# Attention with routed experts on one core: value products in runs of 32, with a probability ring of five groups

### What is the reference?

```python
# x: (2, 2048, 128) f32, 8 heads, key width 16, value width 128 per head; 8 experts, top 2
def attn(x):
    xn = (x - mean) * rsqrt(var + eps) * gamma + beta
    q = (xn @ Wq + bq)   # (B, H, S, 16)
    k = (xn @ Wk + bk)   # (B, H, S, 16)
    v = (xn @ Wv + bv)   # (B, H, S, 128)
    p = softmax(q @ k.T / sqrt(16))
    att = p @ v
    return att.reshape(S, B, D, H).sum(-1).reshape(B, S, D)
x = x + attn(layernorm(x))
# every token: two experts of eight, 128 -> 512 -> 128, silu gate, weighted sum
x = x + ffn(layernorm(x))
```

### What was edited?

A call of `value_products` makes the products of eight steps (four key blocks, 32 matmuls) where it made those of four steps (two key blocks, 16 matmuls), and there are half as many calls. The step at which it runs is again two behind the scores. The ring of probabilities has five groups of four steps, where it had three. The tile `final` is gone: the pieces of the final sum lie in groups 2 to 4 of the ring, which are free by then, and in the buffer of the attention sums.

```diff
-PROBS = 3
+PROBS = 5
+PV_STEPS = 8
...
-    final = sb("final", [P, 6, 8 * D])
...
-    spare = probs[:, 2].rearrange("p a b -> p (a b)")
-    chosen = ([final[:, i] for i in range(4)],
-              [spare[:, 0:8 * D], spare[:, 8 * D:16 * D], final[:, 4], final[:, 5]])
+    spare = probs[:, 2:5].rearrange("p a b c -> p (a b c)")
+    final = [spare[:, 8 * D * i:8 * D * i + 8 * D] for i in range(4)]
+    chosen = (final, [spare[:, 32 * D:40 * D], spare[:, 40 * D:48 * D], o_sb[:, 0].rearrange("p a b -> p (a b)"),
+                      o_sb[:, 1].rearrange("p a b -> p (a b)")])
...
         def value_products(g):
 
-            u, h = g // 8, g // 16
+            first = PV_STEPS * g
+            u, h = first // UNIT, first // (2 * UNIT)
             if g == 0:
                 pe.wait_ge(S["zero_done"], 2)
-            if g % 8 == 0 and u > 0:
+            if first % UNIT == 0 and u > 0:
                 pe.wait_ge(o_done, u)
-            pe.wait_ge(probs_done, 4 * g + 4)
-            for half in range(2):
-                t = 2 * (g % 8) + half
+            pe.wait_ge(probs_done, first + PV_STEPS)
+            for s in range(first, first + PV_STEPS, 2):
+                t, of = s % UNIT // 2, s // 4 % PROBS
                 for c in range(4):
                     last = nc.tensor.matmul(ps_o[VW * c:VW * c + VC, 0:256], vh[:, h // HEADS, h % HEADS, t, :],
-                                            probs[:, g % PROBS, 2 * half + c // 2, 256 * (c % 2):256 * (c % 2) + 256],
+                                            probs[:, of, s % 4 + c // 2, 256 * (c % 2):256 * (c % 2) + 256],
                                             start=(t == 0), stop=(t == KEYB - 1), tile_position=(0, VW * c))
             last.then_inc(pv_done, 1)
...
-            if s >= 3 + LAG and (s - 3 - LAG) % 4 == 0 and (s - 3 - LAG) // 4 < STEPS // 4:
-                value_products((s - 3 - LAG) // 4)
+            last = s - LAG
+            if last > 0 and last % PV_STEPS == PV_STEPS - 1 and last < STEPS:
+                value_products(last // PV_STEPS)
...
             if j == 0 and g >= PROBS:
-                act.wait_ge(pv_done, g - PROBS + 1)
+                act.wait_ge(pv_done, 4 * (g - PROBS) // PV_STEPS + 1)
...
-            act.wait_ge(pv_done, 8 * u + 8)
+            act.wait_ge(pv_done, (u + 1) * UNIT // PV_STEPS)
```

More of the change, by code:

```diff
@@ L617, in _ @@
             load_block(b)
-        sp.wait_ge(pv_done, STEPS // 4)
+        sp.wait_ge(pv_done, STEPS // PV_STEPS)
         for i in range(2):
@@ L632, in _ @@
             sp.wait_ge(sum_done, 2 * i + 2)
-            sp.dma_start(out_rows[:, 8 * D * i:8 * D * i + 8 * D], final[:, i]).then_inc(out_landed, 16)
+            sp.dma_start(out_rows[:, 8 * D * i:8 * D * i + 8 * D], final[i]).then_inc(out_landed, 16)
         sp.wait_ge(out_landed, 64)
@@ L1257, in _ @@
             dve.wait_ge(y_landed[i], 32)
-            tt(final[:, i], final[:, i], chosen[1][i], ALU.add).then_inc(sum_done, 1)
+            tt(final[i], final[i], chosen[1][i], ALU.add).then_inc(sum_done, 1)
             dve.wait_ge(sum_done, 2 * i + 1)
-            tt(final[:, i], final[:, i], base[:, 8 * D * i:8 * D * i + 8 * D], ALU.add).then_inc(sum_done, 1)
+            tt(final[i], final[i], base[:, 8 * D * i:8 * D * i + 8 * D], ALU.add).then_inc(sum_done, 1)
     @block.gpsimd
```

### What did one profiled run look like?

How to read it: one execution, slowest core, us unless ns; L and a number is a source line. 1 busy time by engine, 2 the same in 40 slices (tenths; PEclk the granted TensorE clock), 3 DMA queues, 4 the chain that set the end, 5 groups by cost and what they waited for, 6 DMA issues and landing times. The chain is left out here.

```text
span 1139.6 us, 21424 instructions
## 1 busy us (share of the span) xinstructions
PE 1040.6 (91%) x7511; PEld 484.9 (43%) x7511; DVE 954.1 (84%) x2227; ACT 721.1 (63%) x1357; POOL 288.8 (25%) x323
## 2 busy tenths in 40 slices
PE   4597999999999999999999999999998899999990
PEld 3312334333333333333333333333333677777770
DVE  8896888989898899889999889999943777777873
ACT  3704777677677767767766776776677556666660
POOL 4746760020020011002002000200200354444442
PEclk9957999999999999999999999999999999999995
DMA  4576761220111122032012202200222568666646
GB/s 119 150 235 201 257 205 64 78 67 2 59 68 47 30 82 62 2 105 49 20 29 92 53 22 84 66 2 1 98 68 98 161 199 292 222 220 214 215 129 237
DMA packets 74118, 125.46 MB, mean 110 GB/s; under 512 B 18835, under 2 KB 46299, under 8 KB 70939
## 3 DMA queue, kind: packets, MB, share of 16 engines
q1 hardware_dynamic: 62091, 93.62, 26.2%
q0 software_dynamic: 10368, 29.24, 7.4%
q10 hardware_dynamic: 1552, 1.23, 0.3%
HBM read 72.30 MB, written 50.76 MB: 108 GB/s over the span
## 5 line engine op out<-in xcount | busy, mean ns | idle before, releaser
L921 DVE TENSOR_REDUCE blockmax<-bank 128x1 f32<-128x512 f32 x1024 | 647.1, 682 | 71.0 <-PE bank L653 71.0
L829 ACT ACTIVATE probs<-bank 128x512 f32<-128x512 f32 x1024 | 537.2, 602 | 263.5 <-PE bank L670 262.5
L653 PE MATMUL bank<-k_st,q_st 96*128 96x512 bf16 x1024 | 401.9, 393 | 21.2 <-DVE blockmax L921 15.9
L670 PE MATMUL bank<-q_st,k_st 99*128 99x512 bf16 x1024 | 388.2, 383 | 11.0 <-DMA q_st<-m_parts 8.0
L685 PE MATMUL bank<-probs,vh 128*17 128x256 f32 x4096 | 270.9, 382 | 3.4 <-ACT probs L829 1.0
L670 PEld LDWEIGHTS bank<-q_st,k_st 99*128 99x128 bf16 x1024 | 99.8, 98 | 196.9 <-ACT probs L829 90.9
L653 PEld LDWEIGHTS bank<-k_st,q_st 96*128 96x128 bf16 x1024 | 100.2, 98 | 181.9 <-DVE blockmax L921 123.9
L685 PEld LDWEIGHTS bank<-probs,vh 128*17 128x17 f32 x4096 | 94.3, 96 | 138.4 <-ACT probs L829 68.1
L1314 POOL DMA_INDIRECT y_scratch<-y_row,to_row x92 | 99.7, 1084 | 127.9 <-DVE y_row L1214 101.4
L1295 POOL TENSOR_TENSOR x_res<-att,x_in 128x512 f32<-128x512 f32 x8 | 10.2, 1272 | 440.8 <-DVE att L974 440.8
L1304 POOL DMA_INDIRECT sorted_scratch<-x_row,slot_i x64 | 62.9, 983 | 162.5 <-DVE slot_i L1064 145.1
(11 more groups left out here) (177 smaller groups left out, 757.6 us busy)
## 6 DMA issues: line engine op xcount, KB each, us to landing
w_sb<-w_scratch SPq DMA_DIRECT2D x23, 1024.0 KB, 6.7
sorted_scratch<-blank SPq DMA_DIRECT2D x8, 2112.0 KB, 7.2
w_scratch<-w_hl POOLq DMA_DIRECT2D x24, 512.0 KB, 3.8
w_sb<-w_scratch SPq DMA_DIRECT2D x23, 512.0 KB, 3.7
w_raw<-in_L_ffn_W_dram POOLq DMA_DIRECT2D x24, 256.0 KB, 6.2
q_st<-m_parts SPq DMA_DIRECT2D x384, 0.5 KB
x_sb<-sorted_scratch SPq DMA_DIRECT2D x23, 264.0 KB, 3.6
final<-y_scratch SPq DMA_DIRECT2D x6, 512.0 KB, 7.8
```

The lines of the kernel that those rows point to most:

```text
L653: nc.tensor.matmul(ps_m[s % 3][:], q_st[0:ROWS, h % STACKS, q:q + P], k_st[0:ROWS, h % STACKS, 512 * j:512 * j + 512], start=True, stop=Tr ...
L670: nc.tensor.matmul(ps_s[s % 3][:], k_st[0:ROWS + 3, h % STACKS, P * t:P * t + P], q_st[0:ROWS + 3, h % STACKS, q:q + 512], start=True, sto ...
L829: nc.scalar.activation(probs[:, g % PROBS, j, :], ps_s[s % 3][:], ACT.Exp).then_inc(probs_done, 1)
L921: vec.tensor_reduce(blockmax[:, u % 2, c, j:j + 1], ps_m[s % 3][:], AX.X, ALU.max).then_inc(max_done, 1)
```

### How long did it take before?

| | before |
|---|---|
| median of three runs | 1146.13 us |
| profiled execution, its own time | 1141.38 us |
| its span | 1139.6 us |
| PE busy | 1040.6 us (91%) |
| VectorE (DVE) busy | 954.1 us (84%) |
| ScalarE (ACT) busy | 721.1 us (63%) |
| 1024 reductions for the maxima, line 921 | 647.1 us |
| 4096 value matmuls, line 685, busy | 270.9 us |

### What happened to the run time?

New time over old: 1.043, so slower.

The changed kernel takes 1194.78 us, the median of four runs (1189.68 to 1197.78), against 1144.88 us for the kernel before (four runs, 1142.89 to 1148.84). The ratio is 1.043, 95% interval 1.038 to 1.048: slower, by about 50 us.

A forecast was written before the change was run, and what follows sets the result against it. TensorE and VectorE were taken to pace attention in turns, with three banks holding TensorE to VectorE's pace. Between +32 us and +50 us it took +42 us, with zero for ring and final sum: 1188 us, range 1163 to 1208.

The forecast's parts named there:

- A change between the two kinds of matmul: Attention stage, TensorE: switching between value and other matmuls costs 0.14 us behind the block and 0.09 ahead, 0.23 in all.
- at most three banks ahead: Attention stage: three banks hold the maximum products, so over eight steps TensorE is held to VectorE's pace, 0.63 us each.
- the saving: Attention stage: 128 fewer changes between matmul kinds would save 29 us, if TensorE alone set the pace.
- VectorE idles about 0.93 us in eight steps: Pause around the block of 32: 2.80 us against 1.87 us of reductions in three banks; idle was 0.70 us.
- The forecast cycle of 5.93 us: Eight attention steps with reductions alone: 8 x 0.625 + 0.93 = 5.93 us, against 5.68 us before.
- +32 us (reductions alone): Lower case for attention: VectorE does only reductions, eight steps go from 5.68 to 5.93 us, +32 us.
- +50 us (none of VectorE's other work falls into the pause): Attention: VectorE's own 5.55 us plus 0.93 idle make 6.48 us for eight steps, 0.39 more, +50 us over 128 cycles.
- +42 taken: Attention: the growth chosen between +32 and +50 us, giving 1188 us for the kernel.
- the upper case: Attention: none of VectorE's own work falls into the pause, so eight steps take 6.48 us, +50 us.
- The larger ring never waits: Ring of probabilities: the larger ring causes no waits, zero change in time.
- the final sum stays as it was: Final sum: it waits for the scattered rows as before, zero change in time.
- The strongest way to the other side: Attention: other VectorE work fills the longer pause, TensorE stays the limit, 29 us saved, 1117 us; faster by over 0.5%: 0.08.

### Why was the prediction right: the pause starves VectorE?

**The main cause.** The change makes the value matmuls in runs of 32 instead of 16. While TensorE makes such a run, it makes no products for the row maxima; this pause became 0.87 us longer (2.40 us, where it was 1.53). VectorE, which has three banks of these products to reduce, runs dry in it, and ahead of the run TensorE cannot get more than three banks in front. A clean cycle of eight steps, one without other work, went from 5.68 to 5.95 us. With each reduction over half of its columns (0.42 us for 0.68), so that VectorE no longer limits that cycle, the same runs of 32 have a cycle of 5.45 us, and the kernel takes 1110.7 us, against 1116.9 us with runs of 16. With the ring and the moved final sum but runs of 16 it takes 1144.6 us, as before.

Point by point:

- *A change between the two kinds of matmul costs 0.14 us behind the block and 0.09 ahead, 0.23 in all.* Right. With the shorter reductions, and so with VectorE out of the way, the cycle with one block in eight steps is 5.68 - 5.45 = 0.23 us shorter than with two. Behind the longer block the gap is the same: its 32 matmuls at 0.85 us for 16 take 1.70 of the 1.85 us up to the next score matmul. The Trainium skill names such a cost in "TensorEngine Tiling (Array Packing)", section "Key Properties": changing the tiling mode drains TensorE. The trace agrees as far as it goes: the value matmuls use four column tiles, the others the whole array, and leaving and coming back cost 0.23 us. The two kinds also differ in type (f32 and bf16), and no run here tells the drain from that.
- *TensorE can run at most three banks ahead, so the saving is not made and the pause costs.* Right. Ahead of the run the maximum matmuls came 0.60 us apart, the pace of VectorE's reductions, and TensorE's waits for them grew from 78.6 to 180.6 us between 200 and 800 us.
- *VectorE idles about 0.93 us in eight steps where it idled 0.70.* Right in kind, and 0.15 us too small: in a clean cycle it was 1.08 us. The eight reductions took 4.87 us in a row, not 8 x 0.625 = 5.0, so VectorE also ran dry sooner. The forecast cycle of 5.93 us was met (5.95) because the two misses nearly cancel.
- *Between +32 us (reductions alone) and +50 us (none of VectorE's other work falls into the pause); +42 taken.* The whole kernel grew by 50 us, within the range. The number of the upper case came about: the average went from 6.10 to 6.49 us for eight steps, and 6.48 was the sum for other work that is never hidden. Its condition held only in part, so the close agreement has some luck in it. VectorE is busy 5.50 us of eight steps (5.55 was taken) and idle 0.99 us (0.93 was taken). Of the 1.1 us of small operations that fold the maxima of a unit, 0.64 us show in the cycle and the rest is hidden; and about 3.5 us of the 50 come from three short stretches at TensorE's 1.2 GHz level, which the sum did not have. Taking the middle was the weak step: it left out where the other work falls. The fold lengthens its cycle by 0.64 us in the changed kernel and by 0.05 before, because it now stands among the reductions that TensorE waits for ahead of the run; with the routing, this side work adds about 12 us. With the fold moved three steps later it cost nothing in its own cycle (5.96 us), though there the row maxima landed late and the kernel took 1206.0 us.
- *The larger ring never waits, and the final sum stays as it was.* Right: with both and runs of 16 the kernel takes 1144.6 us, 0.998 of the kernel before, and from the last exponential to the end pass 269.1 us before and 269.6 us after.
- *The strongest way to the other side, that other work fills the pause and 29 us are saved.* It did not come about. The 0.23 us in eight steps is real, but it was had only with the reductions over half of the columns. Even then the kernel gained only 6 us by the medians over the same kernel with runs of 16 (1110.7 for 1116.9 us, with ranges that overlap), and 12 us in the attention part of one profile each.

### What carries over to other kernels?

Putting short blocks of one kind of matmul together saves the changes between kinds only while TensorE alone sets the pace. Compare the pause that the longer block makes for each consumer with what that consumer has in its buffers: here 2.40 us and 0.42 to the first new result, against three reductions of about 0.61 us. And ask where the occasional small work of that consumer falls. Here it cost nothing in its cycle where it lay in the pause, and 0.64 us where it lay among the reductions that the producer waited for ahead of the pause.

### What did the runs show of the hardware that was not expected?

A bank for scores was worth much more than a bank for the maxima: the same six banks split two and four instead of three and three cost 48 us with the short runs (1194.3 against 1146.2 us), although ScalarE, which reads the score banks, was busy only 63% of the span. TensorE takes both kinds of matmul in one order, and with two score banks its summed waits for the 0.6 us exponentials grew from 90.9 to 243.8 us. And the small transfers that carry the row maxima had so little to spare that three steps of delay, some 2.4 us, made TensorE wait for them 23 times, where it was three.
